# Cross attention: which key tiles TensorE turns, when it turns them, and who evicts and loads

### What does this kernel compute?

```python
def _L0_xattn_ref(x, cond, Wq, bq, Wkv, bkv, Wp, bp):
    ...
    q = jnp.transpose(q * scale, (0, 2, 1, 3))
    k = jnp.transpose(k, (0, 2, 1, 3))
    v = jnp.transpose(v, (0, 2, 1, 3))
    q = _fq_sym(q, axis=-1)
    k = _fq_sym(k, axis=-1)
    v = _fq_sym(v, axis=2)
    attn = jnp.einsum('bhqd,bhkd->bhqk', q, k)
    attn = jax.nn.softmax(attn.astype(jnp.float32), axis=-1)
    attn = _fq_unsigned(attn, axis=-1)
    out = jnp.einsum('bhqk,bhkd->bhqd', attn, v)
    out = jnp.transpose(out, (0, 2, 1, 3)).reshape(B, N, C)
    return out @ Wp + bp
```

### Which lines change?

The scores are no longer scaled in the copies: VectorE multiplies by 1.0 and keeps a maximum, the exponential takes the query scale as its `scale`, and the bias is made by GpSimd in five operations in place of three. The first 23 key tiles are turned by TensorE and the last 24 by DMA. TensorE turns the first two groups in slots 3 and 4 of the step that makes their exponential, and the third in slot 1 of the step after. ScalarE evicts all three groups, and issues the loads of each head in place of SyncE.

```diff
-        CUTS = (0, 24, 47)
+        CUTS = (0, 23, 47)
         NEXP = len(CUTS) - 1
-        NB = 6
+        EDGES = (0, 8, 16, 23, 31, 39, 47)
+        NB = len(EDGES) - 1
...
-        FLOWN = (0,)
-        TURNED = ((3, "act"), (4, "dve"), (5, "act"))
-        NT = len(TURNED)
+        FLOWN = (1,)
+        TURN_AT = ((3, 0), (4, 0), (1, 1))
+        EVAC_AT = ((1, 0), (1, 0), (0, 1))
+        NT = len(TURN_AT)
...
+            LINKS = SG // 2 + 1
+
+            def highest(n, par):
+
+                if not never(n, 2):
+                    pool.wait_ge(s["exp"], NEXP * (n - 2) + 1)
+                    pool.sem_inc(s["held_pool"], 1)
+                for i in range(SG // 2):
+                    last = 2 * i + 2 >= SG
+                    pool.wait_ge(s["copy"], SG * n + (SG if last else 2 * i + 3))
+                    if i > 0:
+                        pool.wait_ge(s["top"], LINKS * n + i)
+                    pool.sem_inc(s["held_pool"], 1)
+                    at = 2 * i + 1
+                    src = top[:, par, 0:1] if i == 0 else high[:, par, i - 1:i]
+                    if last:
+                        pool.tensor_scalar(high[:, par, i:i + 1], src, top[:, par, at:at + 1], None, ALU.max)\
+                            .then_inc(s["top"], 1)
                     else:
...
+                        pool.tensor_scalar(high[:, par, i:i + 1], src, top[:, par, at:at + 1], top[:, par, at + 1:at + 2],
+                                           ALU.max, ALU.max).then_inc(s["top"], 1)
+                pool.wait_ge(s["top"], LINKS * n + SG // 2)
+                pool.tensor_tensor(shift[:, par:par + 1], high[:, par, SG // 2 - 1:SG // 2], nsq[:, ds(n, 1)], ALU.mult)\
+                    .then_inc(s["top"], 1)
+                pool.wait_ge(s["top"], LINKS * n + LINKS)
+                pool.sem_inc(s["held_pool"], 1)
+                pool.tensor_scalar(bias[:, par:par + 1], shift[:, par:par + 1], LN255, None, ALU.add)\
+                    .then_inc(s["bias"], 1)
...
             def turn(n, i, par):
 
                 pe.wait_ge(s["exp"], NEXP * n + part_of(i) + 1)
-                at = turned(i)
-                before = (n, TURNED[at - 2][0]) if at >= 2 else (n - 1, TURNED[at - 2 + NT][0])
-                if not never(before[0], 0):
-                    pe.wait_ge(*evacs(*before))
+                if not never(n, (1 - i) // NT + 1):
+                    pe.wait_ge(s["eva"], NT * n + i - 1)
...
-                    for i in range(g * NT // SG, (g + 1) * NT // SG):
-                        if not never(n, 1):
-                            turn(n - 1, TURNED[i][0], 1 - par)
+                    for i, (slot, lag) in enumerate(TURN_AT):
+                        if slot == g and not never(n, lag):
+                            turn(n - lag, i, (par + lag) % 2)
...
+            def load(h, hp):
+
+                later(act, s["qk"], SG * RT * (h - 1))
+                for part in range(3):
+                    act.dma_start(kT[part * HD:(part + 1) * HD, hp, :], kT_dram[part, ds(h * HD, HD), :])\
+                       .then_inc(s_kq[hp], 16)
+                    act.dma_start(qs[part * HD:(part + 1) * HD, hp, :], qT_dram[ds(h * HD, HD), :])\
+                       .then_inc(s_kq[hp], 16)
+                later(act, s["vr"], VPARTS * h)
+                act.dma_start(vf[:, 0:(TILES - 1) * HD].rearrange("p (j d) -> p j d", d=HD),
+                              v_dram[0:(TILES - 1) * P, :].rearrange("(j p) d -> p j d", p=P)[:, :, ds(h * HD, HD)])\
+                   .then_inc(s["vf"], 16)
+                act.dma_start(vf[0:REST, (TILES - 1) * HD:TILES * HD], v_dram[(TILES - 1) * P:KEYS, ds(h * HD, HD)])\
+                   .then_inc(s["vf"], 16)
 
             def step(n, t, hp, k, n2):
                 par = t % 2
+                if t == 1 and not last_head(hp, k):
+                    load(2 * k + hp + 1, 1 - hp)
...
-                    act.activation(e[:, par, lo:hi], sc[:, par, lo:hi], ACT.Exp, bias=low[:, par, 0:1], scale=-1.0,
+                    act.activation(e[:, par, lo:hi], sc[:, par, lo:hi], ACT.Exp, bias=bias[:, par:par + 1],
+                                   scale=sq[:].rearrange("p h t -> p (h t)")[:, ds(n, 1)],
                                    accum_out=sums[:, hp, t * NEXP + part:t * NEXP + part + 1]).then_inc(s["exp"], 1)
-                    if not never(n, 1):
-                        for i in mine[part * len(mine) // NEXP:(part + 1) * len(mine) // NEXP]:
-                            evac(n - 1, i, 1 - par)
+                    for i, (after, lag) in enumerate(EVAC_AT):
+                        if after == part and not never(n, lag):
+                            evac(n - lag, i, (par + lag) % 2)
...
                 dve.tensor_scalar(sc[:, par, g * GW:(g + 1) * GW].rearrange("p (b n) -> p b n", b=GB),
-                                  ps_s[:, g % 2, :, 0:MW], nsq[:, ds(n, 1)], None, ALU.mult, ALU.min,
+                                  ps_s[:, g % 2, :, 0:MW], 1.0, None, ALU.mult, ALU.max,
                                   accum_out=top[:, par, g:g + 1]).then_inc(s["copy"], 1)
...
-                dve.tensor_copy(et[:, par, i * TB:i * TB + len(group(i)), :].rearrange("p j q -> p (j q)"),
-                                ps_t[:, bank(par, i), 0:cols].bitcast(U16)).then_inc(s["evd"], 1)
```

More of the change, by code:

```diff
@@ L952, in cross_attention @@
         top = sb("top", [P, 2, SG])
-        low = sb("low", [P, 2, SG])
+        high = sb("high", [P, 2, SG // 2])
+        shift, bias = sb("shift", [P, 2]), sb("bias", [P, 2])
         sums = sb("sums", [P, 2, RT * NEXP])
@@ L959, in cross_attention @@
         ps_o = pb("ps_o", [P, 2, 512])
-        s = {n: sem("s_" + n) for n in "nsq pad qk copy top bias exp T evd eva pv chain norm vf vn vr held_sp held_pool".split()}
+        s = {n: sem("s_" + n) for n in "nsq pad qk copy top bias exp T eva pv chain norm vf vn vr held_sp held_pool held_act".split()}
         s_kq = [sem("s_kq0"), sem("s_kq1")]
@@ L965, in group @@
         def group(i):
-            return range(i * TB, min((i + 1) * TB, TILES))
+            return range(EDGES[i], EDGES[i + 1])
         def groups(part):
-            return [i for i in range(NB) if CUTS[part] <= i * TB < CUTS[part + 1]]
-        def turned(i):
-            return [j for j, _ in TURNED].index(i)
+            return [i for i in range(NB) if CUTS[part] <= EDGES[i] < CUTS[part + 1]]
         def part_of(i):
             return next(p for p in range(NEXP) if i in groups(p))
[L981 to L985, removed]
         def bank(par, i):
-            return (NT * par + turned(i)) % 2
+            return (NT * par + i) % 2
         block = ctx.enter_context(nc.Block())
@@ L1018, in _ @@
         def _(sp):
[L1019 to L1034, removed]
             def fly(n, part, par, n2):
@@ L1046, in step @@
             def step(n, t, hp, k, n2):
-                if t == 1 and not last_head(hp, k):
-                    load(2 * k + hp + 1, 1 - hp)
                 for part in FLOWN:
                     fly(n, part, t % 2, n2)
-            sp.wait_ge(s["pad"], 2)
-            load(0, 0)
-            fetch(sp, ahead)
+            sp.wait_ge(s["pad"], 1)
             each_step(sp, step)
@@ L1072, in values @@
                     .then_inc(s["vr"], 1)
-            LINKS = (SG - 2) // 2 + (SG - 2) % 2
-            def lowest(n, par):
+            LINKS = SG // 2 + 1
+            def highest(n, par):
                 if not never(n, 2):
                     pool.wait_ge(s["exp"], NEXP * (n - 2) + 1)
[L1080 to L1086, removed]
-                    pool.sem_inc(s["held_pool"], 1)
[L1088 to L1093, removed]
-                    else:
[L1095 to L1100, removed]
@@ L1106, in step @@
                 if not (last_head(hp, k) and t == RT - 1):
-                    lowest(n + 1, 1 - t % 2)
+                    highest(n + 1, 1 - t % 2)
+            pool.wait_ge(s["nsq"], 1)
             pool.memset(e[:, :, KEYS:PAD], 0).then_inc(s["pad"], 1)
             pool.memset(vf[:, (TILES - 1) * HD:TILES * HD], 0.0).then_inc(s["pad"], 1)
-            lowest(0, 0)
+            highest(0, 0)
             for piece in range(VPARTS):
@@ L1130, in turn @@
                 pe.wait_ge(s["exp"], NEXP * n + part_of(i) + 1)
-                at = turned(i)
-                before = (n, TURNED[at - 2][0]) if at >= 2 else (n - 1, TURNED[at - 2 + NT][0])
-                if not never(before[0], 0):
-                    pe.wait_ge(*evacs(*before))
+                if not never(n, (1 - i) // NT + 1):
+                    pe.wait_ge(s["eva"], NT * n + i - 1)
                 for j in group(i):
-                    ins = pe.transpose(ps_t[:, bank(par, i), (j - i * TB) * P:(j - i * TB + 1) * P],
-                                       e[:, par, j * P:(j + 1) * P].bitcast(BF16), identb[:])
+                    at = (j - EDGES[i]) * P
```

(45 more changed lines are left out.)

### What does the profiler show before the change?

How to read it: one execution, slowest core, us unless ns; L and a number is a source line. 1 busy time by engine, 2 the same in 40 slices (tenths; PEclk the granted TensorE clock), 3 DMA queues, 4 the chain that set the end, 5 groups by cost and what they waited for, 6 DMA issues and landing times. The chain is left out here.

```text
span 3241.0 us, 72951 instructions
## 1 busy us (share of the span) xinstructions
PE 2573.9 (79%) x24489; PEld 1479.7 (46%) x24496; DVE 2671.3 (82%) x5732; ACT 2148.0 (66%) x2956; POOL 548.4 (17%) x1098
## 2 busy tenths in 40 slices
PE   5999997999995677777777777777777777776997
PEld 2333333444442445444444444444444454543675
DVE  5888887666665899989989999999999999977433
ACT  5777771133332788778878877887787787873532
POOL 0000000022222322212222222222221222110000
PEclk9999996999997899999989999999999899988899
DMA  5000001134446676676567567577666657552001
GB/s 173 2 2 1 2 2 46 37 105 112 112 112 144 117 125 115 109 123 116 107 122 125 100 116 126 97 122 122 113 111 122 120 99 126 100 124 79 1 0 46
DMA packets 874198, 294.42 MB, mean 91 GB/s; under 512 B 836602, under 2 KB 850666, under 8 KB 872452
## 3 DMA queue, kind: packets, MB, share of 16 engines
q1 hardware_dynamic: 873988, 291.94, 45.6%
HBM read 75.03 MB, written 39.90 MB: 35 GB/s over the span
## 5 line engine op out<-in xcount | busy, mean ns | idle before, releaser
L1248 DVE TENSOR_SCALAR_CACHE_REDUCE p_sc<-p_ps_s,p_nsq 128x1000 f32<-128x1000 f32 x1344 | 1605.4, 1254 | 127.8 <-PE p_ps_s L1124 127.6
L1224 ACT ACTIVATE p_e<-p_sc,p_low 128x3072 uint16<-128x3072 f32 x448 | 1249.6, 2789 | 325.9 <-POOL p_low L1089 262.9
L1124 PE MATMUL p_ps_s<-p_kT,p_qs 96*128 96x500 bf16 x2688 | 852.4, 401 | 417.6 <-DVE p_sc L1248 332.9
L1149 PEld LDWEIGHTS p_ps_o<-p_vh,p_et 128*128 128x128 f16 (+1 forms) x10528 | 471.4, 98 | 403.3 <-issue 124.9
L1149 PE MATMUL p_ps_o<-p_vh,p_et 128*128 128x32 f16 (+1 forms) x10528 | 476.6, 178 | 64.1 <-DMA p_et<-p_e 64.1
L1124 PEld LDWEIGHTS p_ps_s<-p_kT,p_qs 96*128 (+1 forms) x2688 | 161.6, 99 | 579.5 <-DVE p_sc L1248 446.2
L1136 PE MATMUL p_ps_t<-identb,p_e 128*128 128x128 bf16 x5152 | 418.7, 226 | 3.9 <-ACT p_e L1224 1.7
L1136 PEld LDWEIGHTS p_ps_t<-identb,p_e 128*128 128x128 bf16 x5152 | 313.7, 101 | 5.9 <-issue 3.2
L1208 ACT ACTIVATE p_et<-p_ps_t 128x512 int32<-128x512 int32 x448 | 249.7, 557 | 70.7 <-PE p_ps_t L1136 70.7
L489 PE MATMUL p_ps_u<-p_pair,p_w 128*64 128x448 f32 x896 | 215.7, 581 | 21.7 <-DVE p_pair L320 18.2
L320 DVE TENSOR_SCALAR p_pair<-p_hn,p_hb 128x112 f32<-128x112 f32 x1120 | 218.1, 271 | 5.2 <-issue 2.9
(11 more groups left out here) (179 smaller groups left out, 2797.7 us busy)
## 6 DMA issues: line engine op xcount, KB each, us to landing
k_parts_T<-p_kTs SPq DMA_DIRECT2D x96, 187.5 KB, 5.9
p_kT<-k_parts_T SPq DMA_DIRECT2D x48, 375.0 KB, 5.4
p_ctxT<-in_ctxT SPq DMA_DIRECT2D x24, 500.0 KB, 4.1
v_rows<-p_vf SPq DMA_DIRECT2D x48, 250.0 KB
p_vf<-v_rows SPq DMA_DIRECT2D x16, 736.0 KB, 10.4
p_qs<-q_ints_T SPq DMA_DIRECT2D x48, 112.0 KB, 6.3
p_xa<-in_x SPq DMA_DIRECT2D x4, 896.0 KB, 10.7
p_y<-in_x SPq DMA_DIRECT2D x1, 3584.0 KB, 13.1
```

Of the source, the lines that this page charges most:

```text
L1124: ins = pe.matmul(ps_s[:, g % 2, b, 0:MW], qs[:, hp, ds(t * P, P)], kT[:, hp, g * GW + b * MW:g * GW + (b + 1) * MW], start=True, stop=True)
L1149: ins = pe.matmul(ps_o[:, hp, ds(t * HD, HD)], et[0:rows, par, j, :].bitcast(FP16), vh[0:rows, hp, j * HD:(j + 1) * HD], start=(j == 0), s ...
L1224: act.activation(e[:, par, lo:hi], sc[:, par, lo:hi], ACT.Exp, bias=low[:, par, 0:1], scale=-1.0, accum_out=sums[:, hp, t * NEXP + part:t ...
L1248: dve.tensor_scalar(sc[:, par, g * GW:(g + 1) * GW].rearrange("p (b n) -> p b n", b=GB), ps_s[:, g % 2, :, 0:MW], nsq[:, ds(n, 1)], None, ...
```

### How fast was the old version?

| what | value |
|---|---|
| time, median of 3 runs | 3247.72 us (3245.32 to 3248.43) |
| the profiled execution, its own time | 3242.87 us |
| its span in the profile | 3241.0 us |
| exponentials of the cross attention, first and last start | 1052.4 and 2897.1 us |
| the stretch from 1046.8 to 2898.6 us: VectorE busy | 1730.71 of 1851.80 us |
| ScalarE, TensorE and GpSimd busy there | 1480.35, 1386.59 and 434.35 us |
| granted TensorE clock there, mean | 0.94 |
| mean busy share of the DMA engines there | 0.65 |

### Faster or slower?

The kernel now needs 13.2% more time.

The kernel took 3672.15 us (3662.85 to 3687.23, 4 runs) against 3246.52 us before: a ratio of 1.132, 95% interval 1.1277 to 1.1363. It is 426 us slower. The forecast had the direction, not the size: 3412 us, in a range up to 3520.

What follows compares the result with a forecast made beforehand. VectorE was taken to bound the cross attention; the change frees it but ties a new loop of 9.0 us against 8.27, +164 us over 224 steps, with load effects cancelling: 3412 us, 3280 to 3520 8 times in 10.

Steps and rivals of the forecast that it cites:

- I set these against each other: Per head: ScalarE's time issuing loads against SyncE's turns no longer queueing, which may return part of 63.0 us; taken as cancelling.
- The loop: Cross attention step: TensorE's turn waits for the same step's exponential; 8.55 to 8.85 us, 9.0 on average, +164 us.
- the 1.5 us that the forecast gave as the most: TensorE's part of the loop, some 3 us, grows by up to 1.5 us at the lower clock.
- allowance for the clock: Cross attention loop: 8.55 to 8.85 us at full TensorE speed, taken as 9.0 on average for slower matmuls.
- The 8.27 us that the forecast compared with: Cross attention step of the kernel before, set against 9.0 us over 224 steps.
- The bias belongs to that loop: From last copy to exponential: 0.69 us, about 1.7 with two more dependent GpSimd operations of 0.29 us and gaps.
- VectorE's saving: Cross attention: the eviction of 687 ns per step leaves VectorE, at most 154 us of gain over 224 steps.
- way to the other side: Second product buffer absorbs TensorE's slot 3 wait, VectorE's copies stay dense: 3130 us; faster by over 0.2% had chance 0.15.

### Why the prediction had the direction and missed the size

The forecast was 3412 us; the kernel took 3672.15.

**The main cause, which the forecast set to nothing.** The loads of each head, moved from SyncE to ScalarE, cost 289 of the 426 us: with these put back on SyncE alone, the kernel took 3383.26 us. The forecast said that the loads cost ScalarE some time per head, that the turning DMA would no longer queue behind them, and "I set these against each other". This is the term of the sum that was mis-sized: 0 in place of 289. ScalarE is held 15 times for about 23 us (341.0 us in all), for the most part in the issue of the head's last load of 14 KB, right behind one of 736 KB. The trace of the kernel before had a size for it: the same small load already held SyncE for a median of 8.25 us. It cost little there, since SyncE's only other work in a step is the turning DMA, for whose late landing the exponentials waited 63.0 us in all.

**Why the hold is 19 us and not 8.** In the new order the second half of the keys is turned by DMA, which starts at the end of a step, just when ScalarE issues the loads. The two transfers run against each other on two queues: the 736 KB load lands in 21.4 us in place of 10.4, and the turning DMA, 5.5 us otherwise, in up to 28.2 us. With the loads issued a few microseconds later in the same step by the same engine, the load landed in 11.8 us, the small load's issue fell from 19.1 to 8.9 us, and the kernel took 3497.81 us, 174 less. With only the small load on SyncE it took 3504.37 us: ScalarE was nearly free, but the collision stayed, and the turning DMA was late. And the kernel before, changed only by moving its loads to ScalarE, took 88 us longer; there the turning DMA has landed by then or has at most 3.0 us to go.

**The loop: its existence right, its size close in part by luck.** The forecast said that a turn in the step of its own exponential, ahead of two of the next tile's products, closes a loop that did not exist, of 8.55 to 8.85 us at full speed and 9.0 on average. With the loads back on SyncE, and so without the holds, TensorE waits 268.4 us before its turns and VectorE 387.0 us for products, where they waited 3.9 and 96.9 us before. The forecast gave this term +164 us; that kernel took 137 us more than the one before. Its steps take 8.86 us on average. The parts were off in both directions. At full clock the loop is 8.03 us, as TensorE does its second turn and last products while VectorE still copies (the forecast had put that time on the path), and the bias takes 1.56 us where 1.7 was taken. At the lower clock a step takes up to about 9.6 us, which bears out the 1.5 us that the forecast gave as the most. Its loop at full clock was 0.5 to 0.8 us too long and its allowance for the clock, up to 9.0 us, too short by as much; the two made up for each other. The 8.27 us that the forecast compared with is an average too, which holds the slow steps around the loads; the median step before is 7.76 us, so even the loop at full clock is longer than that.

**The bias belongs to that loop: right.** Its weight was larger than it looked. Two more dependent GpSimd operations lengthen the way from the last copy to the exponential from 0.69 to 1.56 us. With the old bias and scaled copies put back as well, beside the loads on SyncE, the kernel took 3145.50 us, 238 us less. Of this, 0.82 x 224 = 184 us is the loop at full clock (8.03 to 7.21 us); the rest goes along with TensorE's clock, a granted mean of 0.87 against 0.96. With the long bias kept, the loads on SyncE and the turns moved a step later it took 3125.82 us. Both kernels are faster than the one before, so neither the long bias nor the turn in its own step is slow alone; together they are. The kernel with neither was not run.

**VectorE's saving: real, but hidden.** The forecast bounded it by 154 us for the eviction. It left out that a copy with the constant 1.0 is 59 ns shorter (1254 to 1195 ns), in six copies a step 0.059 x 6 x 224 = 79 us more. With loads, bias and scaled copies put back, the kernel is 101 us faster than before, so what is left of the change helps. How those 101 us divide between the freed VectorE and the moved groups was not measured. The forecast's way to the other side, 3130 us with TensorE's wait absorbed by the second product buffer, nearly came about there (3145.50 us); with the long bias the wait was not absorbed. Put back one after the other, the parts are: 101 us won by turns and evictions, 238 us lost by the bias with its copies, 289 us lost by the loads. They add up to the measured 426 us by the way they are taken, which proves nothing; in another order of the steps the shares would differ.

### What carries over to other kernels?

Before issuing a DMA from an engine that computes, read in the trace how long its issue holds the present issuer: a small DMA behind a large one took 8 us to issue. On a compute engine this is time lost to every engine that waits for it, and how much depends on the rest: the same loads on ScalarE cost 289 us in one kernel and 88 us in the other. Ask too what is in flight when the DMA is issued: a transfer on another queue slowed this load from 11.8 to 21.4 us. And when the producer of a step is moved into the same step as its consumer, add up the whole circle, small operations of an idle engine too: 0.87 us per step on GpSimd, busy for only 17% of the whole span, cost most of 238 us.

### What did the runs show of the hardware that was not expected?

- Issuing a 14 KB DMA held ScalarE for a median of 19.1 us when a 736 KB load stood ahead of it and a turning DMA ran on the other queue, and for 8.9 us when that DMA had landed or had at most 3.3 us to go. Issued by SyncE, right after a turning DMA in place of the 736 KB load, it took 0.333 us. Why the issue takes so long was not looked into.
- A second `[128, 1]` operand in the exponential (the scale, read from SBUF) made it longer by 93 ns: 2789 to 2882 ns on average over the same 6000 columns in two halves. The Trainium skill, in "ScalarE: Activation LUTs", section "What ACT_TABLE_LOAD costs", gives about 93 ns for each such operand; the trace agrees.
- VectorE's copy of 1000 columns from PSUM with a running reduction took 1254 ns with a scale read from SBUF and a minimum, and 1195 ns with the constant 1.0 and a maximum. Which of the two makes the difference was not tried.
- After waits of about 1.5 us TensorE was found at either level of its clock: eight turns took 0.62 us at 2.4 GHz in one step and 1.03 us at 1.2 GHz in the next. A step with such a wait was 8.02 us or up to 9.6.
